# A metaformer and mixture-of-experts layer: weight loads reordered, weight preparation spread over the first steps, constant products on TensorE

## The chip, the core and the metric

One core of a Trainium2 chip runs the whole kernel. The metric is device time in microseconds, the median of three runs. Engines are called by the profile's names: PE (TensorE matmuls), PEld (its weight loads), DVE (VectorE), ACT (ScalarE), POOL (GpSimd), SP (SyncE, which here only issues DMAs).

## What is computed

For an image batch of 4 x 128 channels x 128 x 128 pixels every pixel is a token of 128 channels. The layer is, per token (normalisations have no learned scale unless one is named):

```python
t  = ln(x over channels) -> ln0 (g0, b0)               # t0, doubled: two directions give the same
t  = t + silu(ln1(t)) @ W_out                          # t1
wht = ln2(t) @ W_whiten
k  = relu(wht @ W_key)**2                              # 512 hidden channels
t  = t + sigmoid(wht @ W_recep) * (k @ W_value)        # x1, with x added
z  = ln(x1)                                            # z3
p, i = top_k(softmax(z @ router_w + router_b), 2)      # 8 experts
out = x1 + sum_k p_k * (z @ expert_w[i_k] + expert_b[i_k])
```

The weights are prepared once on the chip. W_whiten is multiplied into W_key and W_recep (`merged`), scaled by the ln2 parameters, and completed by its column means (`full`). The expert and router weights get their means taken off and their biases put in (`full_exp`, `full_rout`). The 512-wide part of `full` and all of `full_exp` are each split into a high and a low part (`mix_hi`, `mix_lo`, `exp_hi`, `exp_lo`), so that three products of the faster 32-bit form stand for one exact product.

## The kernel before

The tokens are taken in 128 groups of 512 (four tiles of 128). A step `s` works on up to nine groups at once, each at another stage: it turns in group s + 2 and normalises it, makes t0 of group s, z1, silu, `att` and t1 of group s - 1, z2 with key, recep of group s - 2, the value product and x1 of group s - 3, z3, router and the eight expert products of group s - 4. There are 135 steps. The first nine are written out (`FIRST_LOOPED`), 116 run in a loop unrolled by four, and the last ten are written out again. Each engine has its own program in the order of the code (`run_steps`), and the engines meet on semaphores alone. `run_steps` calls a function of the table `prepare` ahead of a named early step; this is where the weights are prepared.

The names and lines that matter here, all in the stretch ahead of the loop:

- ACT issues 15 weight loads (L544) in the order g0 row, b0 row, wout, whiten, key, recep, four columns of the ln1 and ln2 parameters (`cols`, one number per partition), then the expert loads. DVE waits for the first three (`rows_loaded`) in `prepare_rows` (L676 to L678). PE, DVE and ACT wait for the next seven (`mix_loaded`).
- PE in `prepare_mix` ahead of step 1: the merged product (L375, L376), then, once DVE has copied and scaled it, its means (L378, L379). After it come step 1's turn of z1 (L400) and `att` product (L493).
- PE in `prepare_experts` ahead of step 2: means of the expert weights (L387, L388 twice) and of the router (L389, L390); it then waits until DVE has finished `full_exp` and `full_rout`. After it come step 2's turns of z2 and z1 (L400), `att` (L493), the key product (L367 to L369, relu on ACT at L601) and recep (L508).
- DVE in `prepare_mix` ahead of step 1: `merged` (L686, L687), `scaled` (L690), `full` (L692, L693), the split (L696, L698). In `prepare_experts` ahead of step 2: `full_exp`, `full_rout` (L705, L706) and their split (L709, L711). Its steps begin with t0 (L761). L716 takes statistics, L830 adds `att` to t0, L768 and L774 make the low parts of z3 and z2.
- ACT normalises z1, z2, z3 (L549), makes the high parts (L560, L569) and the full copies (L562, L588), silu (L594), relu and square (L601, L606). POOL computes the reciprocal deviations (L941, L931), on which L549 waits.
- PSUM has eight banks. The means of the experts use banks 2 and 6, the router's bank 7; `att` is bank 1, the key product banks 3 to 6, z1 is turned into bank 7.

Of the kernel before, what the change touches and what calls it, by code (L numbers as in the profile page):

```python
# [31 lines left out]
P = 128  # L32
TILES = 4
# [4 lines left out]
ALU = mybir.AluOpType  # L38
# [26 lines left out]
def metaformer_layer(  # L65
# [41 lines left out]
    with ExitStack() as ctx:  # L107
# [13 lines left out]
        expert_means, rout_means = (bank[2], bank[6]), bank[7][:, 0:router_w.shape[1]]  # L121
# [242 lines left out]
        def _(pe):  # L364
# [6 lines left out]
            def prepare_mix():  # L371
# [4 lines left out]
                pe.matmul(bank[4][:, 0:C], whiten[:], keyrecep[:, HID:], start=True, stop=True).then_inc(merged_done, 1)  # L376
                pe.wait_ge(scaled_ready, 1)
# [3 lines left out]
            def prepare_experts():  # L381

                pe.wait_ge(experts_loaded, 16 * EXPERT_LOADS)
                pe.wait_ge(silu_ready, 1)
                for h, means in enumerate(expert_means):
                    part = slice(h * TOKENS, (h + 1) * TOKENS)
                    pe.matmul(means[:], less_over_c[:], raw_exp[:, part], start=True, stop=False)  # L387
                    pe.matmul(means[:], over_c[0:1, :], exp_bias[:, part], start=False, stop=True)  # L388
                pe.matmul(rout_means, less_over_c[:], raw_rout[:], start=True, stop=False)  # L389
# [23 lines left out]
            def step(s, q):  # L413
# [124 lines left out]
            run_steps(pe, step, {1: prepare_mix, 2: prepare_experts, 4: await_experts})  # L538
# [3 lines left out]
        def _(act):  # L542
# [10 lines left out]
            def step(s, q):  # L553
# [31 lines left out]
                g = s - 2  # L585
                if live(g):
                    wait_for(act, z2_lo_ready, g)
                    act.activation(z2_full[:], turn_a[:], ACT.Identity, bias=1.0).then_inc(z2_full_ready, 1)  # L588

                g = s - 1  # L590
                if live(g):
                    wait_for(act, z1_turned, g)
                    wait_for(act, att_done, g - 1)
                    act.activation(silu[:], turn_b[:], ACT.Silu, bias=b1_col, scale=g1_col).then_inc(silu_ready, 1)  # L594
# [58 lines left out]
            load(b0_row[:], ln0_b.unsqueeze(0).to_broadcast([P, C]), rows_loaded)  # L653
            load(wout[:], w_out_t, rows_loaded)
# [3 lines left out]
            for i, column in enumerate((ln1_g, ln1_b, ln2_g, ln2_b)):  # L658
                load(cols[:, i:i + 1], column.unsqueeze(1), mix_loaded)
# [12 lines left out]
        def _(dve):  # L672
# [8 lines left out]
            def prepare_mix():  # L681
# [8 lines left out]
                dve.tensor_scalar(scaled[:], merged[:], b2_less_g2, None, ALU.mult).then_inc(scaled_ready, 1)  # L690
                dve.wait_ge(mix_means_done, 1)
# [8 lines left out]
            def prepare_experts():  # L700

                dve.wait_ge(expert_means_done, 1)
                for h, means in enumerate(expert_means):
                    part = slice(h * TOKENS, (h + 1) * TOKENS)
                    dve.tensor_tensor(full_exp[:, part], means[:], raw_exp[:, part], ALU.add)  # L705
                dve.tensor_tensor(full_rout[:, 0:E], rout_means, raw_rout[:], ALU.add).then_inc(full_ready, 1)  # L706
                dve.wait_ge(full_ready, 2)
                dve.wait_ge(weights_split, 1)
# [46 lines left out]
            def step(s, q):  # L755
                k = q % SLOTS

                if live(s):
# [240 lines left out]
```

## Time and profile before

| | us |
|---|---|
| median of 3 runs | 2063.08 |
| lowest, highest run | 2059.73, 2064.11 |
| the profiled execution's own time | 2062.01 |
| its span, first to last instruction | 2060.2 |
| PE busy in it | 2020.4 (98%) |
| DVE, ACT, POOL busy | 1905.9 (93%), 1837.6 (89%), 1126.3 (55%) |

The page of the profile gives, of one execution, the busy time of each engine, the chain of work that ended last and the costliest groups of instructions. Views of the trace give the same for a stretch of time: the timeline in order of start, the chain of waits piece by piece, and windows with busy times and the granted TensorE clock (1.00 is 2.4 GHz, 0.50 is 1.2 GHz). A matmul of 32-bit numbers is two instructions, so "x8" at L493 is four products. An entry in square brackets at the end of a timeline row is idle time of the engine ahead of the row and what ended it.

### The profile page before, as it was taken

How to read it: one execution, taken by the hardware profiler on the slowest of the kernel's cores; microseconds unless marked ns; L12 is line 12 of the kernel's file. 1: busy time of each engine (PE TensorE's matmuls, PEld its weight loads, DVE VectorE, ACT ScalarE, POOL GpSimd, SP SyncE). 2: the span in 40 equal slices, each digit the busy share in tenths (PEclk: the TensorE clock that was granted, in tenths of full speed). 3: DMA queues.
4: the chain of work that ended last, by engine and by line, in shares of the span. 5: the costliest groups of instructions: out<-in, count | busy, mean ns of one | idle time of the engine just before them, and what ended most of it. 6: DMA issues, size and time to landing. Idle time of an engine off the chain costs nothing.

```text
span 2060.2 us, 49185 instructions
## 1 busy us (share of the span) xinstructions
PE 2020.4 (98%) x13404; PEld 1761.2 (85%) x13404; DVE 1905.9 (93%) x6162; ACT 1837.6 (89%) x4484; POOL 1126.3 (55%) x1554
## 2 busy tenths in 40 slices
PE   5999999999999999999999999999999999999998
PEld 3888888888888888888888888888888888888887
DVE  5799999999999999999999999999999999999975
ACT  2899999999999999999999999999999999999985
POOL 1355555555555555555555555555555555555553
PEclk9999999999999999999999999999999999999999
DMA  3399999999999999999999999999999999999987
GB/s 69 65 177 187 185 189 184 183 189 188 180 190 187 181 190 188 181 189 186 183 186 191 182 185 188 185 183 190 186 183 188 186 180 191 183 183 189 185 156 154
DMA packets 240935, 366.86 MB, mean 178 GB/s; under 512 B 27267, under 2 KB 159619, under 8 KB 224772
## 3 DMA queue, kind: packets, MB, share of 16 engines
q0 software_dynamic: 91008, 297.84, 75.8%
q1 hardware_dynamic: 146736, 67.24, 14.6%
q10 hardware_dynamic: 3156, 1.39, 0.4%
q8 instruction: 14, 0.23, 0.1%
q14 instruction: 21, 0.17, 0.0%
HBM read 35.01 MB, written 33.55 MB: 33 GB/s over the span
## 4 chain that ended last, share of the span: by engine, by line
PE 96%; issue 1%; DVE 1%; DMA 1%; ACT 1%; POOL 0%; SPq 0%; POOLq 0%; DVEq 0%; ACTq 0%
PE psum L431 22%; PE psum L367 17%; PE psum L369 17%; PE psum L368 17%; PE psum L400 9%; PE psum L493 6%; PE psum L508 6%; PE psum L453 2%; DMA weighted<-weighted 0%; DMA x_in<-in_x 0%; ACT z L549 0%; PE psum L388 0%; PE psum L387 0%; DVE centred L737 0%; DMA weighted<-x 0%
## 5 line engine op out<-in xcount | busy, mean ns | idle before, releaser
L853 DVE TENSOR_TENSOR weighted<-psum,gates 128x1024 f32<-128x1024 f32 x384 | 465.4, 1213 | 44.5 <-PE psum L369 29.7
L431 PE MATMUL psum<-wvalue,squared 128*128 128x128 f32 x4096 | 501.1, 276 | 1.2 <-ACT squared L606 1.2
L431 PEld LDWEIGHTS psum<-wvalue,squared 128*128 128x128 f32 x4096 | 479.4, 193 | 1.4 <-ACT squared L606 1.4
L549 ACT ACTIVATE z<-t,shift,rstd 128x128 f32<-128x128 f32 x1024 | 425.0, 512 | 17.6 <-POOL shift L944 14.4
L367 PE MATMUL psum<-exp_hi,z_hi 128*128 128x512 f32 x1024 | 415.7, 406 | 1.0 <-DVE weighted L853 1.0
L900 POOL DMA_DIRECT2D weighted<-weighted x378 | 406.4, 1075 | 4.8 <-issue 4.6
L369 PE MATMUL psum<-exp_hi,z_lo 128*128 128x512 f32 x1024 | 404.2, 395 | 0.0
L368 PE MATMUL psum<-exp_lo,z_hi 128*128 128x512 f32 x1024 | 404.0, 394 | 0.0
L941 POOL TENSOR_TENSOR rstd<-var_eps,minus_half 128x12 f32<-128x12 f32 (+1 forms) x129 | 290.1, 2248 | 162.1 <-DVE var_eps L726 162.1
L601 ACT ACTIVATE relu<-psum 128x512 f32<-128x512 f32 x512 | 304.1, 594 | 22.0 <-PE psum L369 8.3
L606 ACT ACTIVATE squared<-relu 128x512 f32<-128x512 f32 x512 | 308.0, 631 | 0.0
L642 ACT ACTIVATE weighted<-psum,gates 128x128 f32<-128x128 f32 x1024 | 278.1, 382 | 29.4 <-PE psum L369 27.5
L921 POOL TENSOR_TENSOR paced<-minus_half 128x1 f32<-128x1 f32 x132 | 42.0, 320 | 392.5 <-DMA weighted<-weighted 383.1
L400 PE MATMUL psum<-ident,z 128*128 128x128 f32 x1536 | 239.4, 279 | 8.9 <-issue 5.0
L369 PEld LDWEIGHTS psum<-exp_hi,z_lo 128*128 128x128 f32 x1024 | 193.2, 189 | 45.1
L367 PEld LDWEIGHTS psum<-exp_hi,z_hi 128*128 128x128 f32 x1024 | 193.5, 189 | 40.9 <-DVE weighted L853 1.6
L368 PEld LDWEIGHTS psum<-exp_lo,z_hi 128*128 128x128 f32 x1024 | 193.6, 189 | 39.2
L400 PEld LDWEIGHTS psum<-ident,z 128*128 128x128 f32 x1536 | 179.3, 142 | 51.2 <-issue 30.3
L367 PE MATMUL psum<-z_hi,mix_hi 128*128 128x512 f32 x512 | 213.3, 417 | 0.0
L549 ACT ACTIVATE z<-x,shift,rstd 128x128 f32<-128x128 f32 x512 | 210.9, 497 | 2.2 <-POOL shift L933 2.2
L931 POOL TENSOR_TENSOR rstd<-var_eps,minus_half 128x4 f32<-128x4 f32 x128 | 133.6, 1043 | 141.0 <-DVE var_eps L726 141.0
L369 PE MATMUL psum<-z_hi,mix_lo 128*128 128x512 f32 x512 | 203.0, 396 | 0.0
(95 smaller groups left out, 3719.8 us busy)
## 6 DMA issues: line engine op xcount, KB each, us to landing
weighted<-weighted POOLq DMA_DIRECT2D x126, 1024.0 KB, 8.8
weighted<-weighted POOLq DMA_DIRECT2D x126, 512.0 KB, 6.1
x_in<-in_x SPq DMA_DIRECT2D x512, 64.0 KB, 3.2
t<-x_tok POOLq DMA_DIRECT2D x128, 256.0 KB, 5.9
weighted<-weighted POOLq DMA_DIRECT2D x126, 256.0 KB, 6.7
weighted<-x POOLq DMA_DIRECT2D x126, 256.0 KB, 3.8
out<-y_out SPq DMA_DIRECT2D x504, 64.0 KB, 1.7
raw_exp<-in_expert_w ACTq DMA_DIRECT2D x1, 512.0 KB
```

The source lines that it names most:

```text
L367: pe.matmul(dst, lhs_hi, rhs_hi, start=True, stop=False)
L368: pe.matmul(dst, lhs_hi, rhs_lo, start=False, stop=False)
L369: return pe.matmul(dst, lhs_lo, rhs_hi, start=False, stop=True)
L400: last = pe.transpose(dst[:, i * P:(i + 1) * P], src_tile(i), ident[:])
L431: last = pe.matmul(value[:, t * C:(t + 1) * C], squared[:, j, t * P:(t + 1) * P], wvalue[:, j, :], start=(j == 0), stop=(j == HB - 1))
L549: last = act.activation(dst[:, t, :], src[:, t, :], ACT.Identity, bias=shift[:, row, t:t + 1], scale=rstd[:, row, t:t + 1])
L601: act.activation(relu[:, j, :], hidden[j][:], ACT.Relu).then_inc(relu_ready, 1)
L606: act.activation(squared[:, j - 1, :], relu[:, j - 1, :], ACT.Square).then_inc(squared_ready, 1)
L642: last = act.activation(weighted[:, q, e, t * C:(t + 1) * C], expert_pairs[t % PAIRS][:, e * C:(e + 1) * C], ACT.Copy, scale=gates[:, t, e ...
L853: dve.tensor_tensor(weighted[:, q, :, t * C:(t + 1) * C], expert_pairs[t % PAIRS].rearrange("p (e c) -> p e c", e=E), gates[:, t, :].unsqu ...
L900: pool.dma_start(weighted[:, slot, 0:n].rearrange("p e t -> p (e t)"), weighted[:, slot, n:2 * n].rearrange("p e t -> p (e t)"), accum_op= ...
L941: pool.tensor_tensor(rstd[:, lo:hi], var_eps[:, lo:hi], minus_half[:, 0:hi - lo], ALU.pow).then_inc(rstd_t_ready, 1)
```

## The change

ACT issues the four `cols` loads ahead of `wout`. On PE a function `keep_busy(n)` multiplies two constant tiles (`over_c` by `less_over_c`, filled with 1/128 and -1/128) n times into bank 2; nothing reads the product. It is called with 24 ahead of the merged product and with 14 behind it. The means of the mix and of the experts are both made ahead of step 2. The router's mean goes to bank 1 instead of bank 7 and waits for t1. On DVE the preparation is cut in four: `merged` and `scaled` ahead of step 1, `full` and its split near the end of step 1, `full_rout` and `full_exp` inside step 2 behind the low part of z2 and ahead of t0, and the split of the experts ahead of step 4. PE's waits go to the products that need the data. On ACT step 2 makes silu ahead of the full copy of z2.

```diff
-        expert_means, rout_means = (bank[2], bank[6]), bank[7][:, 0:router_w.shape[1]]
+        expert_means, rout_means = (bank[2], bank[6]), bank[1][:, 0:router_w.shape[1]]
...
+            def keep_busy(n):
+
+                pe.wait_ge(fills_ready, 1)
+                for _ in range(n):
+                    pe.matmul(bank[2][:, 0:P], over_c[:], less_over_c[:], start=True, stop=True)
...
-                pe.wait_ge(weights_split, 1)
-                pe.wait_ge(full_ready, 2)
-
-            def await_experts():
-
-                pe.wait_ge(weights_split, 2)
+                pe.wait_ge(full_ready, 1)
...
                 def multiply_key():
                     wait_for(pe, z2_lo_ready, s - 2)
+                    if isinstance(s, int) and s == 2:
+                        pe.wait_ge(weights_split, 1)
+                        pe.wait_ge(full_ready, 3)
...
+                        if isinstance(g, int) and g == 1:
+                            pe.wait_ge(full_ready, 2)
...
                     wait_for(pe, z3_lo_ready, g)
+                    if isinstance(g, int) and g == 0:
+                        pe.wait_ge(weights_split, 2)
...
-            run_steps(pe, step, {1: prepare_mix, 2: prepare_experts, 4: await_experts})
+            run_steps(pe, step, {1: merge_mix, 2: prepare_means})
...
+                if isinstance(s, int) and s == 2:
+                    make_silu()
+                    copy_z2()
+                else:
+                    copy_z2()
+                    make_silu()
...
+            for i, column in enumerate((ln1_g, ln1_b, ln2_g, ln2_b)):
+                load(cols[:, i:i + 1], column.unsqueeze(1), mix_loaded)
             load(wout[:], w_out_t, rows_loaded)
...
+                if isinstance(s, int) and s == 2:
+                    finish_experts()
+                    make_t0()
...
+                if isinstance(s, int) and s == 1:
+                    finish_mix()
...
-            run_steps(dve, step, {0: prepare_first, 1: prepare_mix, 2: prepare_experts})
+            run_steps(dve, step, {0: prepare_first, 1: prepare_mix, 4: split_experts})
```

PE's program from its start to step 1's `att` product (L493). Names with z are the normalised tokens, `ident` the identity for turning. Before:

```order
L375 MATMUL psum<-keyrecep,whiten 128x512 [waits fills_ready,mix_loaded,ident_loaded]
L376 MATMUL psum<-keyrecep,whiten 128x128
L378 MATMUL psum<-scaled,over_c 128x512 [waits scaled_ready]
L379 MATMUL psum<-scaled,over_c 128x128
L400 MATMUL psum<-ident,z 128x128 [waits z1_ready]
L400 MATMUL psum<-ident,z 128x128 x3
L493 MATMUL psum<-wout,silu 128x128 [waits rows_doubled,silu_ready]
L493 MATMUL psum<-wout,silu 128x128 x3
```

The same place now (`att` is L501, the turn L403):

```order
L375 MATMUL psum<-less_over_c,over_c 128x128 [waits fills_ready,ident_loaded]
L375 MATMUL psum<-less_over_c,over_c 128x128 x23
L382 MATMUL psum<-keyrecep,whiten 128x512 [waits fills_ready,mix_loaded]
L383 MATMUL psum<-keyrecep,whiten 128x128
L375 MATMUL psum<-less_over_c,over_c 128x128 [waits fills_ready]
L375 MATMUL psum<-less_over_c,over_c 128x128 x13
L403 MATMUL psum<-ident,z 128x128 [waits z1_ready]
L403 MATMUL psum<-ident,z 128x128 x3
L501 MATMUL psum<-wout,silu 128x128 [waits rows_doubled,silu_ready]
L501 MATMUL psum<-wout,silu 128x128 x3
L389 MATMUL psum<-scaled,over_c 128x512 [waits scaled_ready]
L390 MATMUL psum<-scaled,over_c 128x128
```

The means of the mix moved from ahead of the first turn to behind the first `att` product, and 24 and 14 constant products came in around the merged product.

PE's program from the last of the means to step 2's key product. Before:

```order
L389 MATMUL psum<-raw_rout,less_over_c 128x8
L390 MATMUL psum<-rout_bias,over_c 128x8
L400 MATMUL psum<-ident,z 128x128 [waits z2_ready,full_ready,weights_split]
L400 MATMUL psum<-ident,z 128x128 x3
L400 MATMUL psum<-ident,z 128x128 [waits silu_ready,z1_ready]
L400 MATMUL psum<-ident,z 128x128 x3
L493 MATMUL psum<-wout,silu 128x128 [waits t1_ready,silu_ready]
L493 MATMUL psum<-wout,silu 128x128 x3
L367 MATMUL psum<-z_hi,mix_hi 128x512 [waits z2_lo_ready]
```

Now:

```order
L397 MATMUL psum<-raw_rout,less_over_c 128x8 [waits t1_ready]
L398 MATMUL psum<-rout_bias,over_c 128x8
L403 MATMUL psum<-ident,z 128x128 [waits z2_ready,full_ready]
L403 MATMUL psum<-ident,z 128x128 x3
L403 MATMUL psum<-ident,z 128x128 [waits silu_ready,z1_ready]
L403 MATMUL psum<-ident,z 128x128 x3
L501 MATMUL psum<-wout,silu 128x128 [waits t1_ready,full_ready,silu_ready]
L501 MATMUL psum<-wout,silu 128x128 x3
L367 MATMUL psum<-z_hi,mix_hi 128x512 [waits full_ready,weights_split,z2_lo_ready]
```

The turn of z2 no longer waits for the finished expert weights (`full_ready` stands at 1 there now, at 2 before); `att` and the key product do.

DVE's program at the start of step 2, between the centring of group 2 (`centred`) and the next statistics (BN_STATS). Before:

```order
L737 SCALAR_TENSOR_TENSOR centred<-x_tok,neg_mean,g_row 128x128 x3
L705 TENSOR_TENSOR full_exp<-psum,raw_exp 128x512 [waits expert_means_done]
L705 TENSOR_TENSOR full_exp<-psum,raw_exp 128x512
L706 TENSOR_TENSOR full_rout<-psum,raw_rout 128x8
L709 CAST exp_hi<-full_exp 128x1024 [waits weights_split,full_ready]
L711 TENSOR_TENSOR exp_lo<-full_exp,exp_hi 128x1024 [waits weights_hi_ready]
L761 SCALAR_TENSOR_TENSOR t<-centred,rstd,b_row 128x128 [waits centred_ready]
L761 SCALAR_TENSOR_TENSOR t<-centred,rstd,b_row 128x128 x3
L774 SCALAR_TENSOR_TENSOR z_lo<-psum,z_hi 128x512 [waits z2_hi_ready]
```

Now:

```order
L762 SCALAR_TENSOR_TENSOR centred<-x_tok,neg_mean,g_row 128x128 x3
L803 SCALAR_TENSOR_TENSOR z_lo<-psum,z_hi 128x512 [waits z2_hi_ready]
L725 TENSOR_TENSOR full_rout<-psum,raw_rout 128x8 [waits expert_means_done]
L728 TENSOR_TENSOR full_exp<-psum,raw_exp 128x512 x2
L787 SCALAR_TENSOR_TENSOR t<-centred,rstd,b_row 128x128 [waits centred_ready]
L787 SCALAR_TENSOR_TENSOR t<-centred,rstd,b_row 128x128 x3
L741 BN_STATS bn<-t 128x6 [waits t0_ready]
```

The low part of z2 moved ahead of the expert weights, and the cast and the split of the experts left this place.

## Rows read from the trace of the kernel before

**Rows 1.** Windows: length, busy (count) PE PEld DVE ACT POOL, PEclk, DMA, GB/s.

```profile
61.80:65.20 3.40, 0.00 (x0) 0.00 (x0) 2.32 (x8) 3.40 (x9) 1.12 (x2) 0.81 0.27 77
65.20:70.70 5.50, 5.43 (x26) 5.46 (x27) 1.38 (x2) 4.22 (x11) 1.06 (x2) 0.50 0.28 48
...
99.15:114.68 15.53, 15.53 (x107) 13.60 (x105) 14.26 (x47) 14.31 (x36) 8.53 (x12) 1.00 0.77 151
```

**Rows 2.** Chain of waits, 18 to 44 us: start, us on the chain, what.

```profile
18.94 0.60 DVE merged L686
...
19.85 0.56 DVE scaled L690
...
22.53 0.43 PE psum L379 x2
...
24.68 2.08 PE psum L493 x8
26.76 1.71 PE psum L387 x2
...
35.00 0.54 PE psum L390 x2
...
36.95 0.71 DVE exp_hi L709
...
37.68 1.23 DVE exp_lo L711
...
41.91 2.07 PE psum L493 x8
```

**Rows 3.** Timeline ahead of step 2: start, us, engine, line, operation.

```profile
1.68 0.45 ACTq L544 DMA_DIRECT2D wout<-in_w_out_t  x1
...
2.61 0.43 SPq L334 DMA_DIRECT2D ident<-in_identity  x1
...
9.77 0.22 DVE L676 TENSOR_SCALAR g_row<-g_row 128x128 f32<-128x128 f32 x1
...
12.34 2.05 PE L375 MATMUL psum<-keyrecep,whiten 128*128 128x512 f32 x2 [12.34 <-DMA cols<-in_ln_b]
...
18.04 1.65 ACT L549 ACTIVATE z<-t,shift,rstd 128x128 f32<-128x128 f32 x4 [7.65 <-POOL shift L944]
...
25.11 1.13 DVE L761 SCALAR_TENSOR_TENSOR t<-centred,rstd,b_row 128x128 f32<-128x128 f32 x4
...
26.96 0.67 DVE L830 TENSOR_TENSOR t<-psum,t 128x512 f32<-128x512 f32 x1
...
31.37 3.19 ACT L549 ACTIVATE z<-t,shift,rstd 128x128 f32<-128x128 f32 x8 [6.74 <-POOL shift L944]
```

**Rows 4.** DMA issues up to 60 us: KB each, median us to landing.

```profile
wout<-in_w_out_t ACTq DMA_DIRECT2D x1, 64.0 KB, 5.9
...
ident<-in_identity SPq DMA_DIRECT2D x1, 64.0 KB, 6.1
...
cols<-in_ln_b ACTq DMA_DIRECT2D x2, 0.5 KB, 6.6
```

**Rows 5.** Timeline: key products of step 2 on PE, low part of z3 on DVE.

```profile
46.34 0.63 PE L367 MATMUL psum<-z_hi,mix_hi 128*128 128x512 f32 x1
...
47.28 0.39 PE L367 MATMUL psum<-z_hi,mix_hi 128*128 128x512 f32 x1
...
67.78 0.69 DVE L768 SCALAR_TENSOR_TENSOR z_lo<-psum,z_hi 128x512 fp32r<-128x512 f32 x1 [2.67 <-ACT z_full L562]
```

**Rows 6.** Chain of waits in step 3, from the turn of z1 on.

```profile
55.62 0.45 PE psum L400 x4
...
56.10 0.79 ACT silu L594
...
56.93 1.16 PE psum L493 x8
```

**Rows 7.** Chain of waits behind the loop's end.

```profile
1965.65 3.23 issue
```

More of the change, by code:

```diff
@@ L376, in prepare_mix, with prepare_means @@
                 pe.matmul(bank[4][:, 0:C], whiten[:], keyrecep[:, HID:], start=True, stop=True).then_inc(merged_done, 1)
+                keep_busy(14)
+            def prepare_means():
                 pe.wait_ge(scaled_ready, 1)
@@ L583, in step, with copy_z2, make_silu @@
                     normalise_z1()
[L585 to L594, printed above, removed]
+                def copy_z2():
+                    g = s - 2
+                    if live(g):
+                        wait_for(act, z2_lo_ready, g)
+                        act.activation(z2_full[:], turn_a[:], ACT.Identity, bias=1.0).then_inc(z2_full_ready, 1)
+                def make_silu():
+                    g = s - 1
+                    if live(g):
+                        wait_for(act, z1_turned, g)
+                        wait_for(act, att_done, g - 1)
+                        act.activation(silu[:], turn_b[:], ACT.Silu, bias=b1_col, scale=g1_col).then_inc(silu_ready, 1)
+                if isinstance(s, int) and s == 2:
[4 more added lines that the diff above has]
+                    make_silu()
                 for j in range(HB + 1):
@@ L657, in _ @@
             load(keyrecep[:, HID:], w_recep_t, mix_loaded)
-            for i, column in enumerate((ln1_g, ln1_b, ln2_g, ln2_b)):
-                load(cols[:, i:i + 1], column.unsqueeze(1), mix_loaded)
             load(raw_exp[:].rearrange("p (e c) -> p e c", e=E), expert_w.rearrange("e d c -> d e c"), experts_loaded)
@@ L690, in prepare_mix, with finish_mix @@
                 dve.tensor_scalar(scaled[:], merged[:], b2_less_g2, None, ALU.mult).then_inc(scaled_ready, 1)
+            def finish_mix():
                 dve.wait_ge(mix_means_done, 1)
@@ L698, in prepare_mix, with finish_experts, split_experts @@
                 dve.tensor_tensor(mix_lo[:], full[:, 0:HID], mix_hi[:].bitcast(F32), ALU.subtract).then_inc(weights_split, 1)
-            def prepare_experts():
+            def finish_experts():
                 dve.wait_ge(expert_means_done, 1)
+                dve.tensor_tensor(full_rout[:, 0:E], rout_means, raw_rout[:], ALU.add).then_inc(full_ready, 1)
                 for h, means in enumerate(expert_means):
                     part = slice(h * TOKENS, (h + 1) * TOKENS)
[L705 to L708, printed above, removed]
+                    last = dve.tensor_tensor(full_exp[:, part], means[:], raw_exp[:, part], ALU.add)
+                last.then_inc(full_ready, 1)
+            def split_experts():
+                dve.wait_ge(full_ready, 3)
                 dve.tensor_copy(exp_hi[:], full_exp[:]).then_inc(weights_hi_ready, 1)
@@ L756, in step, with make_t0 @@
                 k = q % SLOTS
-                if live(s):
-                    dve.wait_ge(centred_ready, count(s))
-                    for t in range(TILES):
-                        last = dve.scalar_tensor_tensor(t0[:, k, t, :], centred[:, t, :], rstd[:, X, t:t + 1], b0_row[:],
-                                                        ALU.mult, ALU.add)
-                    last.then_inc(t0_ready, 1)
+                def make_t0():
+                    if live(s):
+                        dve.wait_ge(centred_ready, count(s))
+                        for t in range(TILES):
+                            last = dve.scalar_tensor_tensor(t0[:, k, t, :], centred[:, t, :], rstd[:, X, t:t + 1], b0_row[:],
+                                                            ALU.mult, ALU.add)
+                        last.then_inc(t0_ready, 1)
+                if not isinstance(s, int) or s != 2:
+                    make_t0()
                 if live(s - 4):
@@ L775, in step @@
                                              ).then_inc(z2_lo_ready, 1)
+                if isinstance(s, int) and s == 2:
+                    finish_experts()
+                    make_t0()
                 if live(s - 3):
```

6 lines of the change are left out of this document (3 added, 3 removed).

## The prediction

> **What bounds the kernel now.** I read the windows first. In a step of the loop PE is busy 15.53 of 15.53 us, beside 14.31 on ACT and 14.26 on DVE, at a granted clock of 1.00 [rows 1]: PE is the bound there, and the change leaves the loop as it is. So whatever it is worth is decided ahead of the loop, and a shift of the early steps passes to the end one for one. The span is 2060.2 us and the execution's own time 2062.01, 1.8 outside the span, which the change doesn't touch.
>
> Then I followed the chain of waits through the first 44 us and looked at what PE does on it. It makes the means of the mix (0.43 us of it at 22.53), turns z1 behind them at 22.96, makes `att` from 24.68, and from 26.76 to 35.54 the means of the expert weights; DVE then finishes and splits these, and only then, at 41.91, does step 2's `att` begin [rows 2]. Meanwhile the normalised z2 and z1 of step 2 had been ready since 34.56 (31.37 + 3.19 [rows 3]). The preparation of the experts thus stands on the path, 41.91 against 34.56.
>
> Thirdly the clock. The windows print 1.00 from the start, but durations say otherwise: the same key product took 0.63 at 46.34 and 0.39 at 47.28 [rows 5], and four `att` products took 2.08 and 2.07 at 24.68 and 41.91 [rows 2] against 1.16 at 56.93 [rows 6]. So PE ran at the lower level (1.2 GHz) until about 46.8, 4.9 us after it had begun to work without a gap at 41.91. The second lower stretch is recorded: after 3.40 us without PE work the clock stands at 0.50 from 65.2 to 70.7, in which PE was busy 5.43 of 5.50 us [rows 1].
>
> **The change, part by part.** *Constant products.* PE begins when `ident` has landed: issue at 2.61 [rows 3] and 6.1 us [rows 4], so 8.7, where it stood idle until 12.34 [rows 3]. One 128 x 128 product takes 0.43 at the lower level [rows 2] and half, 0.22, at the upper. No row shows how long such a row of products runs before the clock rises. The nearest are 4.9 us (41.9 to 46.8) and 5.5 us (65.2 to 70.7); I take 5.2 and for the range 3 to 7. Then 12 of the 24 run low (5.2 us) and 12 high (2.6): done at 16.5. With 3 us it is 15.4, with 7 it is 17.4. The merged product costs 1.71 + 0.43 at the low level [rows 2], 1.07 at the high one: 17.6 (16.4 to 18.5). DVE takes `merged` up at 18.94 [rows 2], so the delay from 12.34 costs nothing. Fourteen more products, 3.0 us, end at 20.6 (19.4 to 21.5). Step 1's z1 is ready at 18.04 + 1.65 = 19.69 [rows 3]. So the second batch itself is late by about 0.9 us; that is its price.
>
> *Means of the mix behind `att`.* The first turn no longer waits for `scaled` (19.85 + 0.56) and for the means up to 22.96 [rows 2]. From 20.6 on the turn, silu and `att` go at upper-level durations: from 55.62 to 58.09 is 2.47 [rows 6], plus 0.36 for a first product that starts cold in its queue and the hand-over to DVE (26.96 - 26.76 [rows 2, 3]), 2.83 in all. So DVE adds `att` (L830) at 23.4 against 26.96. DVE is free for that: t0 and statistics took from 25.11 to 26.96 at most [rows 3], 1.85 us, now from 20.41, so 22.3.
>
> *Finishing the mix.* DVE's 2.2 us for `full` and its split (between 22.96 and 25.11 [rows 2, 3]) now follow the statistics of step 1, while POOL computes; the normalisations on ACT don't wait for them. From L830 to the normalisations is 31.37 - 26.96 = 4.41, unchanged: they run from 27.8 to 31.0 (3.19 [rows 3]).
>
> *Means of the experts.* On PE they begin behind `att` and the mix's 1.07, at 24.4. At the lower level they took 26.76 to 35.54 = 8.8 [rows 2]; at the upper that is 4.4: 28.8, ahead of z2 at 29.4. Should the clock fall half-way, they end near 31. Either way they lie beside ACT's normalisation, of which step 2 needs both halves, so I cost them at nothing. This cover is what the gain hangs on: all at the lower level they would end at 34 and cost 3.
>
> *Step 2.* Behind z1 (31.0) come its turn, twice the 0.45 of the upper level, silu, 0.79 [rows 6] with hand-overs of 0.1, then `att` at 32.8. I take the turn and `att` at the lower level, as before, since PE has short gaps from 28.8 on, and a gap is what preceded the low stretch at 65.2. The new waits: `full_rout` is one short operation behind the low part of z2, at about 32.5; `full_exp` is done by 33.8, while `att` at the lower level ends at 34.9. So the key product waits for nothing new. `att` at 32.8 against 41.91 is 9.1 us earlier.
>
> *Steps 3 and 4.* Step 3 follows from the key products as before. Step 4 gets the experts' split on DVE, 0.71 + 1.23 [rows 2]; DVE sat idle there for 2.67 ahead of the low part of z3 [rows 5], which hides it with 0.7 to spare. PE's 3.4 us without work and the lower clock after it remain.
>
> *Loads.* `wout` moves behind four issues of about half a microsecond and lands at 1.68 + 2.0 + 5.9 = 9.6 [rows 3, 4]; DVE took it up at 9.77 [rows 3]. With the columns' 6.6 us it is 10.3, half a microsecond late. Between 0 and 0.5 I take 0, and a shift of z1 by 0.5 would vanish behind the constant products anyway. As for rules: four-byte columns landed 6.6 us after their issue, `wout` 5.9 [rows 4]. The Trainium skill ("DMA: Bandwidth & Descriptors", Specifications) says that pieces under 512 B don't reach line rate, because the engine reads, modifies and writes. By that the columns in front would hold `wout` back; the row leaves it 0.7 us, and the sum moves by none of it or by half a microsecond.
>
> *Sum.* 2062.0 - 9.1 = 2052.9. The median of the runs stands 1.1 above the profiled execution, within their spread of 2059.7 to 2064.1, so I predict **2053**.
>
> **Rivals.** *The clock stays up from the constant products to step 2.* For it: PE's gaps are shorter than the 3.4 us ahead of 65.2. Against it: several follow each other. Then turn and `att` take 0.45 and 1.16: key products begin at 33.9, when `full_exp` is done, against 44.0 (41.91 + 2.07): 10.1 us gained, 2051.9. If the low stretch at 65.2 went as well (half of 5.5), it would be 2049.2.
>
> *The constant products don't raise the clock* (slower). For it: PE worked from 26.76 to 35.54 with hardly a gap and was still at the lower level at 41.91 [rows 2]. Against it: behind 65.2 it rose during plain 128-column products like these [rows 1]. It decides at 12 or so products: without a rise 24 end at 8.7 + 10.3 = 19.0, the merged product at 21.2, the other 14 at 27.2; the turn comes 4.2 later than at 22.96, L830 at 31.2. The expert means then start at 33.2 and end at 42.0, and two turns, silu and hand-overs put `att` at 44.6 against 41.91: 2.7 us slower, 2064.7.
>
> *The code's new place.* At 1965.65 the chain holds 3.23 us in which ACT waited for nothing recorded, behind the loop's end [rows 7]. PE's program grows by 38 products; if such a pause goes or comes twice, the time shifts by 3.2 either way: 2049.7 or 2056.1. The Trainium skill ("Runtime: NRT & Kernel Launch", Instruction fetch mechanics) says that a taken branch out of the loaded blocks stops an engine until the code is fetched; nothing recorded here tells whether this pause is one. ACT's own number of instructions doesn't change, which speaks against.
>
> *The change doesn't do what it says:* the gain is lost at step 4 because DVE's split delays the low part of z3. It has 0.7 us to spare, so at most about 1 us goes: 2054.
>
> **How the numbers follow.** Chances: forecast 0.70 with the step-4 loss in it, clock stays up 0.12, no rise 0.09, the code's place 0.05, anything else 0.04. The constant products' end moves the forecast by 1 either way, and the runs before spread by 2.2 either way: 2049.7 to 2056. To the low side I reach for the clock that stays up, to the high side for `wout` and a late turn: **2049 to 2057.5**; the no-rise case, half of the code's place and the rest stay outside. A measurement of this kernel tells about 0.2%, 4.1 us, from no change. Faster than that: forecast, clock up, most of the code's place, 0.89. Same: no rise mostly, 0.08. Slower, if no rise comes with a late `wout`: 0.03.
>
> **What would show it.** In the changed kernel's profile: PE busy from 8.7 without a gap and a first recorded rise of the clock (or 0.22 per product) by 16; `merged` on DVE not later than 19.8; the turn of z1 right behind the last constant product, at 19.4 to 21.5; L830's first row near 23.4; eight normalisations from 27.8; the second `att` at 32 to 33; the end of step 4's gap on PE 8 to 11 us ahead of 65.2. Wrong: constant products of 0.43 up to the last, a wait of `att` or the key product for `full_ready`, DVE's `z_lo` of step 4 behind the split without idle time ahead of it, or a gap on PE at `rows_loaded`.

## The result and the profile after

The changed kernel takes 2051.34 us in the median of 6 runs (2048.66 to 2053.26), the kernel before 2060.06 in 6 (2057.38 to 2064.11): a ratio of 0.9957, 95% interval [0.9947, 0.9967], or 8.7 us less. 2053 was predicted, with a range of 2049 to 2057.5. The profiled execution took 2051.0 us with a span of 2049.2, against 2062.01 and 2060.2.

PE still fills the looped step. Windows of the changed kernel (columns as in [rows 1]), the last of which answers to the loop's row there:

```profile
28.20:34.80 6.60, 5.00 (x17) 4.22 (x18) 5.31 (x16) 2.92 (x6) 0.46 (x1) 0.50 0.28 53
...
55.50:58.80 3.30, 3.30 (x17) 3.27 (x17) 1.50 (x3) 3.05 (x8) 1.07 (x2) 0.50 0.46 79
99.15:114.68 15.53, 15.53 (x105) 13.58 (x104) 14.81 (x49) 14.30 (x36) 8.69 (x13) 1.00 0.87 169
```

In the loop PE is busy 15.53 of 15.53 us, as before. The two upper rows are the stretches at the lower granted clock: one during step 2 and one of 3.4 us in step 4, where the kernel before had 5.5 us and more [rows 1].

The time is won ahead of step 3. The chain of waits of the changed kernel (start, us on the chain, what) against [rows 2] and [rows 6]:

```profile
2.61 4.38 DMA ident<-in_identity
...
7.04 7.51 PE psum L375 x48
14.55 0.86 PE psum L382 x2
...
15.63 3.13 PE psum L375 x28
18.76 0.45 PE psum L403 x4
...
20.06 1.17 PE psum L501 x8
...
21.26 0.70 DVE t L863
...
25.69 0.03 ACT z L559
...
28.93 1.13 PE psum L403 x4
...
30.91 2.07 PE psum L501 x8
...
45.70 1.16 PE psum L501 x8
```

`merged`, `scaled` and the means are no longer on it: it goes from `ident` through the constant products (L375), the turn of z1 (L403), `att` (L501) and DVE's addition (L863, before L830) to ACT's normalisations. The second `att` starts at 30.91 instead of 41.91. What left the chain, and what sets its pace, is in the timeline (start, us, engine, line, operation, idle time before it):

```profile
6.64 0.71 DVE L757 STREAM_TRANSPOSE x_tok<-x_in 128x512 f32<-128x512 f32 x1 [6.64 <-DMA x_in<-in_x]
...
16.69 1.65 ACT L559 ACTIVATE z<-t,shift,rstd 128x128 f32<-128x128 f32 x4 [7.26 <-POOL shift L979]
...
17.51 0.68 DVE L705 COPY merged<-psum 128x512 f32<-128x512 f32 x1
...
22.14 1.02 PE L394 MATMUL psum<-raw_exp,less_over_c 128*128 128x512 f32 x2
...
27.48 0.63 PE L403 MATMUL psum<-ident,z 128*128 128x128 f32 x4 [0.53 <-ACT z L559]
...
30.07 1.28 DVE L728 TENSOR_TENSOR full_exp<-psum,raw_exp 128x512 f32<-128x512 f32 x2
...
30.08 0.78 ACT L606 ACTIVATE silu<-psum,cols 128x512 f32<-128x512 f32 x1 [0.73 <-PE psum L403]
...
32.63 0.77 PE L367 MATMUL psum<-z_hi,mix_hi 128*128 128x512 f32 x1
...
53.99 0.65 PE L403 MATMUL psum<-ident,z 128*128 128x128 f32 x4 [3.44 <-ACT z L559]
```

Three things are to be seen. The experts' means (from 22.14, four rows of 1.0 to 1.1 us) are done before z2 is: the turn of z2 waits for ACT alone. On ACT, silu follows the turn of z1 at once (30.08), ahead of the full copy of z2. And the first z1 is ready at 18.34 (16.69 + 1.65), 1.35 earlier than before [rows 3], though the change moves nothing ahead of it on DVE and ACT but loads: the turning-in of group 0 (`x_tok`), which waits for its DMA, starts at 6.64 instead of 8.00. The DMA issues of the weights (KB each, median us to landing) go the same way:

```profile
ident<-in_identity SPq DMA_DIRECT2D x1, 64.0 KB, 4.4
wout<-in_w_out_t ACTq DMA_DIRECT2D x1, 64.0 KB, 4.7
...
cols<-in_ln_b ACTq DMA_DIRECT2D x2, 0.5 KB, 4.5
```

All three landed faster than in [rows 4], `ident` 1.7 us.

### The profile page after: what moved, and what is told of

It is laid out like the page before. It is cut to its first block, busy times and chain, and to the rows that moved or that the text cites. A ratio compares the mean times of both kernels' runs of the same rounds, so it can differ in the third digit from the quotient of the medians.

```text
span 2049.2 us, 49337 instructions
## 1 busy us (share of the span) xinstructions
PE 2022.1 (99%) x13480; PEld 1764.7 (86%) x13480; DVE 1906.0 (93%) x6162; ACT 1840.8 (90%) x4484; POOL 1121.7 (55%) x1554
## 4 chain that ended last, share of the span: by engine, by line
PE 96%; ACT 1%; issue 1%; DMA 1%; POOL 0%; DVE 0%; SPq 0%; POOLq 0%; ACTq 0%; DVEq 0%
PE psum L434 22%; PE psum L369 17%; PE psum L368 17%; PE psum L367 17%; PE psum L403 9%; PE psum L501 6%; PE psum L516 5%; PE psum L456 2%; PE psum L375 1%; ACT z L559 0%; DMA weighted<-weighted 0%; DMA ident<-in_identity 0%; DMA weighted<-x 0%; ACT squared L625 0%; POOL weighted L935 0%
## 5 line engine op out<-in xcount | busy, mean ns | idle before, releaser
L403 PE MATMUL psum<-ident,z 128*128 128x128 f32 x1536 | 238.5, 278 | 8.8 <-ACT z L559 8.2
L403 PEld LDWEIGHTS psum<-ident,z 128*128 128x128 f32 x1536 | 178.6, 141 | 52.3 <-issue 25.8
L368 PE MATMUL psum<-z_lo,mix_hi 128*128 128x512 f32 x512 | 202.6, 396 | 0.0
```

The source lines that it names most:

```text
L368: pe.matmul(dst, lhs_hi, rhs_lo, start=False, stop=False)
L403: last = pe.transpose(dst[:, i * P:(i + 1) * P], src_tile(i), ident[:])
```

## The experiments

Start of DVE's addition of step 1's `att`, start of the second `att` (both from one profiled execution), and the runs:

| kernel | addition | 2nd `att` | median us (range, runs) | ratio to before |
|---|---|---|---|---|
| before | 26.96 | 41.91 | 2060.06 (2057.38 to 2064.11, 6) | |
| before, a second execution | 26.73 | 38.30 | 2060.41 (1) | |
| changed | 21.26 | 30.91 | 2051.34 (2048.66 to 2053.26, 6) | 0.9957 [0.9947, 0.9967] |
| changed, a second execution | 21.55 | 31.20 | 2049.64 (1) | |
| changed, no constant products | 22.32 | 31.96 | 2053.40 (2050.64 to 2054.51, 6) | 0.9967 [0.9955, 0.9979] |
| changed, first batch only | 21.07 | 30.73 | 2053.04 (2048.64 to 2055.03, 7) | 0.9972 [0.9961, 0.9983] |
| changed, old load order | 23.58 | 33.24 | 2053.23 (2050.72 to 2054.78, 6) | 0.9966 [0.9954, 0.9978] |
| changed, mix first | 25.13 | 34.76 | 2055.65 (2054.39 to 2057.22, 11) | 0.9982 [0.9973, 0.9991] |
| changed, experts first on DVE | 21.50 | 31.16 | 2050.90 (2049.54 to 2051.80, 5) | 0.9961 [0.9948, 0.9975] |
| before, with constant products | 26.27 | 37.84 | 2057.84 (2055.86 to 2059.76, 11) | 0.9989 [0.9980, 0.9998] |
| before, with new load order | 25.73 | 37.63 | 2059.85 (2058.59 to 2061.96, 11) | 1.0000 [0.9991, 1.0009] |
| changed, step 4 filled | 21.94 | 31.60 | 2051.82 (2048.84 to 2053.27, 5) | 0.9965 [0.9952, 0.9979] |
| changed, steps 2 and 4 filled | 21.49 | 30.68 | 2049.26 (2047.74 to 2052.96, 5) | 0.9947 [0.9933, 0.9961] |

Each ratio is to the runs of the kernel before in the same batch of runs. Their median was 2060.06 or 2060.07, but 2059.07 for four variants (first batch only, mix first, experts first, step 4 filled) and 2060.89 for the last, so variants are compared by their ratios. Intervals that overlap don't part two variants by time; there the traces have to, by the starts in the second and third column. The starts of a variant of the kernel before are best held against the second execution of that kernel: in the first one PE's clock rose late, as is shown further down.

### Are the constant products needed?

```
             def merge_mix():

-                keep_busy(24)
                 pe.wait_ge(mix_loaded, 16 * MIX_LOADS)
...
-                keep_busy(14)
```

> The changed kernel without its 38 constant products. Theory A (the products raise PE's clock, and the means of the experts gain from that): the clock stays at its lower level up to the key products of step 2. Step 1's turn starts at 18.4 (z1 ready) instead of 18.60, but turn, silu and att take 3.8 us instead of 2.6, the means of mix and experts 2.1 + 8.8 us instead of 1.1 + 4.4, so that step 2's second att starts at 35 to 36 instead of 30.91: 4.5 us of the gain go, the time is 2055.8. Theory B (the gain comes from the spread preparation alone, the products only fill waits): att at 30.7 to 31 as with the products, time 2051.3 within 1.

The changed kernel without them, timeline of PE:

```profile
18.22 1.11 PE L401 MATMUL psum<-ident,z 128*128 128x128 f32 x4 [5.48 <-ACT z L557]
20.20 2.08 PE L499 MATMUL psum<-wout,silu 128*128 128x128 f32 x8 [0.87 <-ACT silu L604]
...
23.72 1.02 PE L392 MATMUL psum<-raw_exp,less_over_c 128*128 128x512 f32 x2
...
31.96 2.07 PE L499 MATMUL psum<-wout,silu 128*128 128x128 f32 x8 [0.87 <-ACT silu L604]
```

The first turn and `att` run at the lower level (1.11 and 2.08 instead of 0.60 and 1.16), but the experts' means take 1.02 as with the products: the clock has risen by then, behind `att` and the means of the mix, without any constant product. So the second `att` comes only 1.05 us later, and 6.7 us of the 8.7 stay without a single constant product.

Taking out only the second batch:

```
                 pe.matmul(bank[4][:, 0:C], whiten[:], keyrecep[:, HID:], start=True, stop=True).then_inc(merged_done, 1)
-                keep_busy(14)
```

> The changed kernel with the 24 constant products ahead of the merged product alone, without the 14 behind it. Theory E (the second batch only fills a wait of 2.8 us and holds the first turn up a little): the first turn starts at 18.4 instead of 18.60, the clock is still up for it and for att, and att of step 2 starts at 30.7 to 30.9: time 2051.3 within 1. Theory F (without it the clock falls in the wait): turn, att and the first means at the lower level again, att of step 2 at 32 as in the kernel without any constant products: time 2053.4.

PE then waits 2.56 us ahead of the turn, which starts at 18.34, and turn and `att` still take 0.66 and 1.16: in this execution the clock held through the wait, and the second `att` is 0.18 us earlier, as in Theory E. The median, 2053.04, lies where Theory F put it. The profiled run was the fastest of the seven (2048.64) and the only one with a mean granted clock of 0.997; the other six had 0.993 to 0.995 and took 2051.63 to 2055.03. So it stays open whether the second batch is needed, and the intervals don't part this kernel from the changed one.

### The load order

```
-            for i, column in enumerate((ln1_g, ln1_b, ln2_g, ln2_b)):
-                load(cols[:, i:i + 1], column.unsqueeze(1), mix_loaded)
             load(wout[:], w_out_t, rows_loaded)
...
+            for i, column in enumerate((ln1_g, ln1_b, ln2_g, ln2_b)):
+                load(cols[:, i:i + 1], column.unsqueeze(1), mix_loaded)
```

> The changed kernel with its weight loads in the old order (columns behind recep). Theory C (the new order lets group 0 of x and ident land earlier): group 0 is turned in at 8.0 instead of 6.64 and PE's first constant product starts at 8.7 instead of 7.04; everything behind moves by 1.4 to 1.7 us, time 2052.9. Theory D (the earlier landing was this execution's luck): group 0 at 6.6, ident at 7.0, time 2051.3.

The changed kernel with the four columns back in their old place, DMA issues and timeline:

```profile
ident<-in_identity SPq DMA_DIRECT2D x1, 64.0 KB, 6.3
```

```profile
9.00 7.88 PE L375 MATMUL psum<-less_over_c,over_c 128*128 128x128 f32 x48 [9.00 <-DMA ident<-in_identity]
```

`ident` lands after 6.3 us again, the products start 1.96 us later (9.00 against 7.04), and all that hangs on them does: the second `att` is 2.33 later, the median 1.9. The reverse, the new order alone in the kernel before:

```
             load(b0_row[:], ln0_b.unsqueeze(0).to_broadcast([P, C]), rows_loaded)
+            for i, column in enumerate((ln1_g, ln1_b, ln2_g, ln2_b)):
+                load(cols[:, i:i + 1], column.unsqueeze(1), mix_loaded)
...
-            for i, column in enumerate((ln1_g, ln1_b, ln2_g, ln2_b)):
-                load(cols[:, i:i + 1], column.unsqueeze(1), mix_loaded)
```

> The kernel before with only the new order of the loads. Theory C: group 0 is turned in at 6.6 instead of 8.00, the merged product starts at about 10 instead of 12.34, att of step 2 at 40.5 instead of 41.91; time 1.4 below the kernel before, 2058.7. Theory D: no difference in either place, 2060.

Its landings are short as well (`ident` 4.5, `wout` 5.1), its addition is 1.23 us earlier than before, and its time is the same. In its profiled execution the 24 later value products of step 3 took 4.23 us instead of 2.84 because the clock was low there, so the early start was given back: step 4's turn starts at 62.03, against 61.94 in the second execution of the kernel before.

### The constant products alone

```
             def merge_mix():

+                keep_busy(24)
                 pe.wait_ge(mix_loaded, 16 * MIX_LOADS)
...
+                keep_busy(14)
```

> The kernel before with 24 constant products ahead of the merged product and 14 behind it, and nothing else of the change. Theory A: the clock rises by 14 us, the means of the mix end at about 21.7, att of step 1 at 24.3, the means of the experts take 4.4 instead of 8.8 us and end at 28.7 instead of 35.5; att of step 2 starts at 34 to 35 instead of 41.91, time 7 us below the kernel before: 2053. Theory B: att of step 2 at 41 to 42, the time of the kernel before, 2060.

That missed: 2057.84. The kernel before with the products, timeline of PE, DVE and ACT:

```profile
23.58 1.16 PE L501 MATMUL psum<-wout,silu 128*128 128x128 f32 x8 [0.87 <-ACT silu L602]
...
26.27 0.67 DVE L838 TENSOR_TENSOR t<-psum,t 128x512 f32<-128x512 f32 x1
...
32.95 2.09 PE L408 MATMUL psum<-ident,z 128*128 128x128 f32 x8 [3.57 <-DVE full_rout L714]
...
36.52 0.60 ACT L596 ACTIVATE z_full<-psum 128x512 f32<-128x512 f32 x1 [1.85 <-DVE z_lo L782]
37.02 0.77 ACT L602 ACTIVATE silu<-psum,cols 128x512 f32<-128x512 f32 x1
```

`att` is early and fast, but DVE adds it only at 26.27, since `full`, its split and t0 stand ahead of the addition there. PE's turns then wait 3.57 us for `full_rout`, but that is not what holds the second `att`: z1 is ready only at 33.87, and its turn is done at 35.04. In step 2 DVE has the experts' sums, their split and t0 ahead of the low part of z2 (35.80). ACT's full copy of z2 (`z_full`) waits for that, and silu stands behind the copy, so that it starts 1.98 us after the turn. Against the second execution of the kernel before, the second `att` is 0.46 earlier. A faster PE is worth little until the order on DVE and ACT lets it through.

### The place of the mix and of the experts

The means of the mix back ahead of the first turn on PE, and `full` with its split back ahead of t0 on DVE:

```
                 keep_busy(14)
-
-            def prepare_means():
-
                 pe.wait_ge(scaled_ready, 1)
...
-            run_steps(dve, step, {0: prepare_first, 1: prepare_mix, 4: split_experts})
+            run_steps(dve, step, {0: prepare_first, 1: lambda: (prepare_mix(), finish_mix()), 4: split_experts})
```

> The changed kernel with the mix's preparation in the old place: means of the mix ahead of step 1's turn on PE, full and its split ahead of step 1's t0 on DVE. Theory G (what the change gains is mostly that step 1 no longer waits for the mix): the turn starts at 20.2 instead of 18.60, but DVE adds att (L863) only after means, full, split (2.2 us), t0 and statistics, at 24.2 instead of 21.26; everything behind moves by 2.9 us, time 2054.2. Theory H (the mix's place is worth nothing, the experts' place is the gain): L863 later by the turn's 1.6 at most and att of step 2 within 0.5 of 30.91: 2051.3 to 2052.

Timeline of this kernel:

```profile
20.97 0.60 PE L403 MATMUL psum<-ident,z 128*128 128x128 f32 x4
...
21.17 0.75 DVE L714 SCALAR_TENSOR_TENSOR full<-merged,cols,psum 128x512 f32<-128x512 f32 x1 [1.50 <-PE psum L387]
...
22.44 1.16 PE L501 MATMUL psum<-wout,silu 128*128 128x128 f32 x8 [0.87 <-ACT silu L606]
...
25.13 0.67 DVE L863 TENSOR_TENSOR t<-psum,t 128x512 f32<-128x512 f32 x1
```

The addition is 3.87 later than in the changed kernel, and DVE's queue sets it: `full` waits for the means, and from its start at 21.17 `full`, the split, t0 and statistics take 3.96 us, while `att` is done at 23.60. Some 0.8 of the 3.87 is not the edit's: in this execution `scaled` was done at 19.66 instead of 19.05, and the means began 0.23 behind it because the second batch ran late. So the mix's place is worth about 3.0 us by the trace and 5.2 by the ratios (0.9982 - 0.9957 of 2060), the largest single part. Its interval lies outside that of the changed kernel.

The experts' sums and split back ahead of t0 on DVE in step 2:

```
-                if not isinstance(s, int) or s != 2:
-                    make_t0()
+                make_t0()
...
-                if isinstance(s, int) and s == 2:
-                    finish_experts()
-                    make_t0()
...
+            run_steps(dve, step, {0: prepare_first, 1: prepare_mix, 2: lambda: (finish_experts(), split_experts())})
```

> The changed kernel with the experts' part of DVE in the old place: full_rout, full_exp and their split ahead of step 2's t0, with PE's order and waits as changed. Theory G: the low part of z2 comes after 3.4 us of this work and 1.1 of t0, at 32.1 instead of 29.39, but the key product waits for att until 33.0 anyway; L863 moves by 0.5 at most: time 2051.3 to 2051.8. Theory H: the key product starts 3 to 4 us later than 32.63, time 2054.5 or more.

The second `att` is 0.25 later, about what `ident` and the products were later in it; the median is no worse. ACT in this kernel:

```profile
30.32 0.78 ACT L606 ACTIVATE silu<-psum,cols 128x512 f32<-128x512 f32 x1 [0.72 <-PE psum L403]
...
32.77 0.60 ACT L599 ACTIVATE z_full<-psum 128x512 f32<-128x512 f32 x1 [1.67 <-DVE z_lo L802]
```

The low part of z2 does come later, at 32.05 instead of 29.39, and ACT's copy of z2 waits for it. It costs nothing because the changed kernel makes silu ahead of that copy, and because the key product stands behind `att` anyway (32.89). With the old order on ACT silu would start behind the copy, at about 33.3 instead of 30.32 (an estimate: a copy took 0.5 us up to the next start in the rows above, 36.52 to 37.02). So this run doesn't show that the place of the experts on DVE is worth nothing in itself, only that it is worth nothing once silu goes first. No run takes the order on ACT out alone.

### Step 4, and the clock kept up

```
+            def fill_step():
+
+                keep_busy(14)
+
...
-            run_steps(pe, step, {1: merge_mix, 2: prepare_means})
+            run_steps(pe, step, {1: merge_mix, 2: prepare_means, 4: fill_step})
```

> The changed kernel with 14 more constant products on PE ahead of step 4, where it waits 3.4 us for z3. Theory: the clock stays at its upper level there, the turns take 0.65 and 0.45 instead of 0.65 and 1.10, 24 value products 2.68 instead of 3.77 us, and step 5 starts 1.5 to 2.2 us earlier in executions in which the clock had fallen: time 2049.5. Rival: the clock falls all the same or z3 is what is late: time 2051.3.

Windows of this kernel around step 4:

```profile
51.00:55.00 4.00, 3.65 (x33) 3.46 (x33) 3.00 (x8) 4.00 (x10) 1.51 (x2) 1.00 0.22 66
55.00:58.00 3.00, 3.00 (x27) 2.82 (x27) 2.07 (x7) 3.00 (x8) 1.06 (x2) 1.00 0.00 0
```

No lower stretch is left in step 4, but the median is 2051.82, no better. A likely reason came from a second execution of each kernel, unchanged:

> The kernel before, unchanged, a second profiled execution. If the length of a looped step is set anew in each execution, it can come out at 15.55 us instead of 15.53, and the span within 2 to 3 us of 2060.2; the stages up to step 4 repeat to 0.1 us where the clock's level is the same, and to 1 us for each product stretch where it is not. If the step's length belongs to the kernel, it is 15.527 us again and the span 2060.0 to 2060.4.

> The changed kernel, unchanged, a second profiled execution. If the length of a looped step and the clock's fall at step 4 are set anew in each execution, either can differ from the first profile: 15.53 instead of 15.55 us a step gives a span 2.3 us shorter (2046.9), no fall at step 4 another 1.5 us less (2045.4). If they belong to the kernel, the span is 2049.0 to 2049.4 with 15.547 us a step and the low level from 55.4 to 58.8 us.

In the second execution of the changed kernel step 4's wait on PE was 3.44 us as in the first, and the clock did not fall: the value products behind it took 2.84 instead of 3.98. Filling the wait wins nothing in an execution in which the clock doesn't fall there. The second execution of the kernel before, timeline:

```profile
25.45 1.02 PE L387 MATMUL psum<-raw_exp,less_over_c 128*128 128x512 f32 x2
...
36.98 0.60 ACT L588 ACTIVATE z_full<-psum 128x512 f32<-128x512 f32 x1 [1.85 <-DVE z_lo L774]
37.48 0.77 ACT L594 ACTIVATE silu<-psum,cols 128x512 f32<-128x512 f32 x1
38.30 2.07 PE L493 MATMUL psum<-wout,silu 128*128 128x128 f32 x8 [2.81 <-ACT silu L594]
```

Here the clock was up in the experts' means, and the second `att` came at 38.30, 3.6 us earlier than in the execution that the prediction was worked out from. Yet its span, 2058.6, is only 1.6 shorter. The tanh of the gates in the loop (count, shortest, median and longest in ns, first and last start in us), first of the profiled execution of the kernel before, then of its second:

```profile
L617 ACT ACTIVATE gate_tanh<-psum x103: 598/600/604, 202.8 to 1786.5; 128x512 f32<-128x512 f32 x103
```

```profile
L617 ACT ACTIVATE gate_tanh<-psum x103: 599/600/603, 198.4 to 1784.2; 128x512 f32<-128x512 f32 x103
```

That is 1583.7 and 1585.8 us for 102 steps: 15.53 and 15.55 us a step. Two lengths of one and the same kernel, worth 2.1 us over these steps and about 2.4 over all 116.

Lastly a kernel was run that tries to hold the clock up through step 2 too: two products ahead of the turn of z2, three ahead of that of z1, three ahead of `att` (each into bank 3, the second number), and step 4 filled as above.

```
                 pe.wait_ge(full_ready, 1)
+                keep_busy(2, 3)
...
+                if isinstance(s, int) and s == 2:
+                    keep_busy(3, 3)
                 g = s - 1
...
+                    if isinstance(s, int) and s == 2:
+                        keep_busy(3, 3)
                     if live(g):
```

> The changed kernel with 14 constant products ahead of step 4's turn, and in step 2 two ahead of the z2 turn, three ahead of the z1 turn and three ahead of the output product: one constant product took 0.235 us at the higher level (28 instructions in 3.29 us), and the three gaps there are 0.53, 0.82 and 0.87 us. Theory H (the short gaps of step 2 are what lets the clock fall at 28.10 us): the clock stays up, z1 turn 0.60 instead of 1.11, second output product 1.16 instead of 2.07, key product about 1.2 us earlier (31.4 instead of 32.63), no fall at step 4; against the changed kernel 1.2 + 1.5 us less where that one has its fall at step 4, so 2048.5 to 2050.5 as the median. Rival I (the level falls whatever PE does in these gaps, or the path of steps 2 and 3 waits for ACT and DVE there): the second output product still takes 2.07 us or the key product still starts at 32.2 to 32.9; median 2050.5 to 2052.

Its timeline of PE, and its windows:

```profile
30.68 1.16 PE L510 MATMUL psum<-wout,silu 128*128 128x128 f32 x8 [0.20 <-ACT silu L615]
31.72 0.47 PE L367 MATMUL psum<-z_hi,mix_hi 128*128 128x512 f32 x1
...
40.43 5.32 PE L439 MATMUL psum<-wvalue,squared 128*128 128x128 f32 x24
...
47.06 1.16 PE L510 MATMUL psum<-wout,silu 128*128 128x128 f32 x8 [0.87 <-ACT silu L615]
```

```profile
32.00:38.70 6.70, 4.81 (x28) 3.91 (x26) 5.56 (x17) 5.61 (x12) 2.50 (x2) 1.00 0.14 39
38.90:45.50 6.60, 5.98 (x28) 5.98 (x29) 1.69 (x5) 3.18 (x8) 1.07 (x2) 0.50 0.23 41
```

The filling does what it should in step 2 (`att` 1.16, key product 0.91 earlier), and the low stretch moves into step 3, where PE is on the path: the value products take 5.32 instead of 2.84, and step 3's `att` stands at 47.06 against 45.70. That is one execution, and one of the slower ones (2052.35); two of the five have a mean granted clock of 0.999 and 1.000, with 2049.26 and 2047.74 us, so by this clock the low stretch is not in each. The median, 2049.26, is the lowest of all, but its interval overlaps that of the changed kernel, so it isn't shown to be faster.

## Why the prediction was right, and where not

**The path of the changed kernel was right.** DVE's addition sets the normalisations 4.43 us later (25.69 - 21.26; 4.41 predicted), these set the turn, silu and the second `att` at the lower level (1.13 and 2.07), and nothing new stands ahead of the key product: `full_exp` is done at 31.35, the key product follows `att` at once. The experts' split in step 4 is hidden: DVE's idle time ahead of the low part of z3 fell from 2.67 [rows 5] to 0.93, 0.7 predicted.

**The loads missed.** "Between 0 and 0.5 I take 0, and a shift of z1 by 0.5 would vanish behind the constant products anyway" was wrong in both halves. `wout` landed not later but sooner (3.61 + 4.7 = 8.3; 9.6 to 10.3 predicted), x_tok started 1.36 earlier (6.64 against 8.00), and `ident` landed at 7.0 instead of 8.7. And since `ident` starts the products, the shift passes through them. With the old order the second `att` is 2.3 us later. This term, put at 0, was 1.4 to 2.3.

**The second batch was put too dear.** Its "0.9 us late" rests on the start at 8.7 and a rise after 5.2 us. The products started at 7.04 and the clock rose about 4 us later, so the batch holds the turn (18.60) by 0.26 behind z1 (18.34). The windows of L375 alone show the rise near 11 by count, though they print 1.00 in both:

```profile
7.00:11.00 4.00, 3.96 (x18) 3.96 (x19) 1.00 1.13 290
11.00:14.40 3.40, 3.40 (x32) 3.36 (x30) 1.00 1.10 208
```

0.22 us for an instruction in the first, 0.11 in the second. Both misses, 1.35 and 0.64, are nearly all that puts the addition at 21.26 instead of 23.4 and the second `att` at 30.91 instead of 32.8. So the stages come about 2 us ahead of the times named as signs, and step 4's gap ends 11.2 us ahead of 65.2, where 8 to 11 was named.

**The cover was not what the gain hangs on.** The sentence "all at the lower level would end at 34 and cost 3" has a condition that doesn't come about: the execution without products shows that the clock rises ahead of the experts' means anyway, at a price of 1.05 at the second `att`. The rival in which the products don't raise the clock fell with the first trace; its argument, that PE had worked from 26.76 to 35.54 at the lower level, was a matter of that one execution, as the second one of the kernel before shows (25.45, 1.02). In that second execution the experts' means end at 30.26, ahead of z1 at 34.33, and are not on the path; the preparation of the experts delays the second `att` on DVE and ACT instead, as in the kernel with the products alone.

**A part of the gain was not named.** "Behind z1 (31.0) come its turn, twice the 0.45 of the upper level, silu" takes for granted that silu starts right behind the turn, but that is the change's new order on ACT, which the prediction neither names nor prices. Between the two second executions the second `att` gains 7.1 us: 5.2 up to the normalisations (31.14 against 25.98), and the other 1.95 because silu waits behind the copy of z2 in the kernel before (37.48, 1.99 behind the turn's end at 35.49) and not in the changed one (30.37, 0.04 behind it). These are readings of two traces; no run tests this part alone.

**The sum was met because two errors work against each other.** The second `att` gained 11.0 us in the profiles, not 9.1, and the profiled times differ by 11.0 as well. But the profiled execution of the kernel before had its clock up late, and stood 2 us above the later median of 2060.06. Between the executions in which the clock was up in the means in both kernels, the gain at the second `att` is 7.1 (38.30 against 31.20). The times of this pair still differ by 10.8: behind step 4's value products it is 8.7 (67.86 against 59.20), since the clock fell there in the one and not in the other, and 1.9 more arise behind the last tanh of the gates. So the second `att` of one pair of executions doesn't settle the time. How often the kernel before runs with a late clock can be told from the mean granted clock of each run: it is 0.997 in the first execution, whose low start is printed as 1.00, and 0.994 in the second. Of 49 other runs of that kernel 10 have 0.997 or more (median 2062.5 us) and 39 have 0.995 or less (median 2059.7). By this mark, which is no trace, the late rise is in about a fifth of the executions, and the prediction was built on one of them. That its 9.1 stands so near to the medians' 8.7 is therefore luck in part: two of its terms made the gain about 2 us too small, and the execution it starts from made it about 2 us too large.

**What the parts are worth.** They don't add: products alone 2.2 us, load order alone 0.2, all together 8.7. Taken out of the whole, the mix's place costs 5.2 by the ratios, the second batch of products 3.1, all products 2.1, the load order 1.9 and the experts' place on DVE 0.8; only the first has an interval outside that of the changed kernel. The order on ACT was not taken out. The code's new place cost nothing visible: the pause behind the loop's end is still there with 3.21 us at 1956.05, 3.23 before [rows 7].

## What to carry to other kernels

Take preparation off the path by its place in each engine's queue, on the engine that adds and on the one that multiplies alike: products that speed up PE gained little as long as the order on DVE and ACT held the result back. Where two engines' orders hide each other's delay, taking one back alone shows nothing, as the experts' place on DVE did here. Look at what a moved load does to the landings on the other queues, not only to its own. And take the phase of the clock and the loop step from two executions, before a sum is built on one.

## What the hardware showed that was not expected

**Landings.** With the four columns of 0.5 KB issued ahead of `wout`, instead of behind `keyrecep`, the columns landed after 4.5 us (6.6 before), `wout` after 4.7 (5.9) and `ident`, on another queue, after 4.4 (6.1). The two reversed runs bear it out (6.3 for `ident` with the old order in the changed kernel, 4.5 with the new one in the kernel before), and so do all 13 profiled executions: 4.4 to 4.8 for `ident` in the nine with the new order, 5.8 to 6.3 in the four with the old one. Why the others gain isn't shown. The Trainium skill ("DMA: Bandwidth & Descriptors", Specifications) says that pieces under 512 B stay below line rate; by that the columns in front would hold the others back, and here the trace shows the reverse.

**The clock between executions.** With the same 3.44 us without PE work ahead of step 4, the granted clock fell to 0.50 in one execution of the changed kernel and stayed at 1.00 in another. Such a stretch is an outcome of one execution and no property of the program.

**Two lengths of a step.** 15.53 or 15.55 us a step, the same in each quarter of the loop of one execution. The kernel before had one in each of its two executions; the changed kernel had 15.55 in both of its own, and 15.53 with step 4 filled. This can make about 2.4 us of the spread between runs, which is 4.6 us for the changed kernel and 6.7 for the one before. What sets it isn't known.
